# Leaving out the memset behind the last six row gathers

## What was changed

The memset is left out behind the gathers of the last two chunks, of two tiles and of one tile: four and two gathers. With ten chunks the condition holds for chunks 1 to 7, so 42 memsets remain of 48. Gathers, their order, and the waits for what they land are as they were.

```diff
                             bass.IndirectOffsetOnAxis(ap=idx[:, n:n + 1], axis=0),
                         ).then_inc(s_landed[c], 16)
-                        if c > 0:
+                        if 0 < c < len(CHUNKS) - 2:
                             need(pool, s_space, spaces)
                             spaces += 1
                             pool.memset(spacer[:], 0.0).then_inc(s_space, 1)
```

## What the kernel has to compute

```python
e = jnp.stack([tbl_0[ids[:, 0]], tbl_1[ids[:, 1]],
...
               tbl_25[ids[:, 25]]], axis=1)                  # 2048 x 26 x 64
x = layer_norm(dense_t @ Wd.T, gd, bd)
y = layer_norm(jnp.einsum('bnd,ed->bne', sparse_t, Ws), gs, bs)
y = jnp.einsum('bne,pn->bep', y, Wsi)
y = layer_norm(y, gsi, bsi)
y = jnp.swapaxes(y, 1, 2)
T = jnp.concatenate([x[:, None, :], y], axis=1)
Z = jnp.einsum('bnd,bmd->bnm', T, T)
Zflat = Z[:, TRIL_I, TRIL_J]
out = layer_norm(Zflat @ Wl.T, gl, bl)
...
h = jnp.concatenate([z, r_dense_t], axis=1)
h = jnp.maximum(h @ W_top1 + b_top1, 0.0)
h = jnp.maximum(h @ W_top2 + b_top2, 0.0)
y = h @ W_top3
```

## The kernel as it stood

| what | value |
|---|---|
| time, median of 3 runs | 132.09 us (132.01 to 132.91) |
| the profiled execution's own time | 132.41 us |
| its span on the slowest core, core 6 | 130.5 us (all cores: 128.5 to 130.5) |
| granted TensorE clock, mean of core 6 | 0.922 |
| busy: PE / DVE / ACT / POOL | 92.8 / 68.1 / 60.3 / 77.9 us |
| chain that ended last: POOL / PE / issue / DMA / ACT | 58 / 24 / 8 / 6 / 3% |
| gathers on GpSimd (line 331) | 52, 50.6 us, mean 974 ns |
| memsets on GpSimd (line 338) | 48, 26.1 us, mean 543 ns |

### Its profile

One profiled execution on the slowest core, in us unless ns is written; L12 is line 12 of the kernel. 1 busy time (PEld: TensorE's weight loads), 2 busy tenths in 40 slices (PEclk: granted clock), 3 DMA queues, 4 the chain that ended last, 5 costly groups with the idle time before them and its releaser, 6 DMA issues.

```text
span 130.5 us, 2634 instructions; the slowest of 8 cores (128.5 to 130.5 us)
## 1 busy us (share of the span) xinstructions
PE 92.8 (71%) x995; PEld 57.5 (44%) x995; DVE 68.1 (52%) x176; ACT 60.3 (46%) x157; POOL 77.9 (60%) x107
## 2 busy tenths in 40 slices
PE   0036238950456999887965894797699999997993
PEld 0025102210345655643543643515356756756991
DVE  0499768220152466785996056992667896220000
ACT  3100330029411365747692424862659557845233
POOL 4278898888888888888888888888000000000000
PEclk9999999999555589999999869959999999999999
DMA  3921571115815111110110101001000000000000
GB/s 83 202 84 20 170 277 20 20 20 151 290 23 180 25 20 25 23 25 20 20 25 19 21 18 24 18 18 23 10 0 5 0 5 5 0 0 0 5 0 0
DMA packets 2983, 6.18 MB, mean 47 GB/s; under 512 B 1237, under 2 KB 1494, under 8 KB 2714
## 3 DMA queue, kind: packets, MB, share of 16 engines
q1 hardware_dynamic: 874, 3.61, 8.2%
q0 software_dynamic: 1664, 1.71, 6.7%
q10 hardware_dynamic: 432, 0.69, 2.2%
HBM read 6.01 MB, written 0.00 MB: 46 GB/s over the span
## 4 chain that ended last, share of the span: by engine, by line
POOL 58%; PE 24%; issue 8%; DMA 6%; ACT 3%; DVE 0%; POOLq 0%
POOL rows L331 38%; POOL spacer L338 19%; PE p_c L392 3%; DMA rows<-table_in,idx 3%; DMA ids_sb<-ids_in 3%; PE p_q L452 2%; PE p_c L452 2%; PE p_rt L423 2%; PE p_z L403 2%; ACT zT L728 2%; PE p_m L423 2%; PE p_q L473 2%; PE p_c L473 2%; PE p_z L482 1%; PE p_m L482 1%
## 5 line engine op out<-in xcount | busy, mean ns | idle before, releaser
L331 POOL DMA_INDIRECT rows<-table_in,idx x52 | 50.6, 974 | 12.7 <-issue 9.0
L338 POOL MEMSET spacer<- 128x512 f32 x48 | 26.1, 543 | 0.1
L392 PE MATMUL p_c<-usb,wcg 128*128 128x512 f32 x32 | 20.3, 753 | 0.0
L360 PE MATMUL p_q<-gram,rowsT 128*128 128x128 f32 x52 | 10.7, 350 | 8.1 <-ACT rowsT L651 8.1
L938 DVE TENSOR_TENSOR prod<-p_q,rows 128x384 f32<-128x384 f32 (+3 forms) x10 | 5.0, 503 | 18.4 <-PE p_q L360 13.6
L963 DVE TENSOR_TENSOR tx<-p_c,crstd 128x512 f32<-128x512 f32 x16 | 10.7, 687 | 7.1 <-ACT crstd L683 7.0
L676 ACT ACTIVATE csq<-p_c 128x512 f32<-128x512 f32 x16 | 9.5, 597 | 10.2 <-PE p_c L392 9.9
L360 PEld LDWEIGHTS p_q<-gram,rowsT 128*128 128x128 f32 x52 | 8.5, 239 | 10.9 <-issue 7.2
L957 DVE TENSOR_REDUCE cvar<-csq 128x16 f32<-128x512 f32 x16 | 10.9, 682 | 3.4 <-ACT csq L676 3.2
L377 PE MATMUL p_u<-mix,rows_n 128*64 128x192 f32 (+4 forms) x128 | 11.0, 319 | 2.2 <-DVE rows_n L949 1.7
L699 ACT ACTIVATE zs<-zst 32x80 f32<-32x80 f32 (+1 forms) x32 | 10.7, 335 | 1.8 <-DVE zst L975 1.4
(11 more groups left out here) (133 smaller groups left out, 124.7 us busy)
## 6 DMA issues: line engine op xcount, KB each, us to landing
wl<-wl_in SPq DMA_DIRECT2D x1, 1280.0 KB, 7.0
w<-w_in SPq DMA_DIRECT2D x1, 1280.0 KB
rows<-table_in,idx POOLq DMA_INDIRECT x52, 2.7
w<-w_in SPq DMA_DIRECT2D x1, 512.0 KB
dense_pack<-dense_pack_in SPq DMA_DIRECT2D x1, 384.0 KB
rows_pack<-rows_pack_in ACTq DMA_DIRECT2D x1, 256.0 KB, 3.5
mix_pack<-mix_pack_in ACTq DMA_DIRECT2D x1, 247.0 KB
small_pack<-small_pack_in ACTq DMA_DIRECT2D x1, 172.5 KB
```

What stands on the lines that cost most here:

```text
L331: pool.indirect_dma_start(rows[:, t, h, :], None, A["table"], bass.IndirectOffsetOnAxis(ap=idx[:, n:n + 1], axis=0),).then_inc(s_landed[c] ...
L338: pool.memset(spacer[:], 0.0).then_inc(s_space, 1)
L360: last = pe.matmul(p_q[:, n * P:(n + 1) * P], rowsT[:, n * P:(n + 1) * P], gram[:].rearrange("p a d -> p (a d)"), start=True, stop=True)
L392: pe.matmul(p_c[h][:], wcg[:], usb[h][:], start=True, stop=True).then_inc(s_c_in, 1)
```

## On the chip

Change in run time: +1.8%.

| | before | changed |
|---|---|---|
| time, median | 132.05 us (4 runs, 131.97 to 132.91) | 134.84 us (4 runs, 134.10 to 138.75; two more 136.20 and 136.27) |
| ratio of the compared runs | | 1.0177, 95% interval 1.0111 to 1.0244 |
| span in the profile, median of cores 0 to 3 / 4 to 7 | 129.0 / 129.4 us | 133.4 / 128.2 us |

The changed kernel is slower by 1.8%. The comparisons leave out runs in which single cores were disturbed; in the profile that follows this holds for cores 0 and 1, so core 3 is read, whose 132.8 us lies within what the compared runs show for that die (130.7 to 133.2 us).

The account below looks back on a forecast made before the run. GpSimd's chain of gathers was taken as the bound, TensorE following in order. Five memsets at 0.41 us bring the last gather 2.0 us earlier: 130.1 us, or 130.9 if the two-tile chunk lands no earlier; middle 130.5, range 129.7 to 132.1.

Parts of the forecast that it names:

- Each memset left out buys 0.41 us, five of them 2.0 us: GpSimd's last gathers: pitch falls from 1.66 to 1.25 us, so the last starts 2.0 us earlier, near 87.7.
- TensorE waits for both chunks and follows by 1.1 to 2.0 us; what is gained stays, 130.1 to 130.9 us: TensorE's last transposes: waits of 1.13 and 1.22 us shrink; 130.1 us if the two-tile chunk lands earlier, otherwise 130.9.
- Five memsets lie between gathers and are a cost of 0.41 us each, nothing more: Last six gathers: of six memsets removed, five delay awaited gathers; each 0.54 us memset gives way to a longer gap.
- If it is slower, then because gathers back to back land later, 6.6 us behind the issue: Final gathers: landing after 6.6 instead of 3.68 us, last at 94.3, kernel 133.0 us; slower by over 1%: chance 0.10.

Follow-up runs that it names:

- repetition: The changed kernel again with no edit, beside the kernel before in alternation: 135.65 us (134.94 to 136.08), ratio 1.0269.

## Review

### Why the prediction was wrong

The main cause: with the memsets gone, the last gathers follow one another every 1.22 to 1.25 us instead of 1.66, and on all four cores of one die TensorE's semaphore increments are then held until about 2 us behind the last gather. The kernel went from 132.05 to 134.84 us. VectorE started on a finished product 5.3 us late on core 3 (84.59 to 89.86 us); in a repetition the four cores waited 5.3 to 6.0 us at that place. With the last gathers earlier but at the old pitch, by leaving out four memsets near the start (the last one 1.4 us earlier on core 6), no such wait appeared there and the kernel took 129.4 to 129.7 us.

- *Each memset left out buys 0.41 us, five of them 2.0 us.* Right: the pitch fell to 1.22 to 1.25 us, and the last gather, forecast near 87.7 us, started at 87.0 to 88.1.
- *TensorE waits for both chunks and follows by 1.1 to 2.0 us; what is gained stays, 130.1 to 130.9 us.* Right in kind on one die, and smaller: its cores' median span fell from 129.4 to 128.2 us, in the repetition from 129.0 to 128.3 (the middle of its runs; 1.2 to 2.0 us were forecast), and from the last transpose to the end it took 37.1 us before and after. But the kernel's time is that of the slowest core.
- *Five memsets lie between gathers and are a cost of 0.41 us each, nothing more.* This is the step that failed. The prediction took a memset whose output nothing reads for pure delay on GpSimd's chain, and priced gathers by when they land. It didn't ask what gathers at a closer pitch do to the other engines. The traced cost is 4.7 us between a core of the die that holds and one of the other: last transposes at 95.64 against 90.98 us, spans of 132.8 against 128.1 us. Of this, 3.1 us are the held increments and 1.5 us matmuls at the lower clock behind them.
- *If it is slower, then because gathers back to back land later, 6.6 us behind the issue.* Not so: on the core that lost, the transposes of the two-tile chunk started at 86.97 us, 2.4 us after that chunk's last gather was issued at 84.59. The data came in time; word of finished matmuls didn't.

The page before had the gathers without memset only at 5 to 11 us, where TensorE has little to report; leaving out four more memsets there, up to 17 us, did no harm either. That stretch was a fair sample of the pitch and none of the side effect.

The trace before did show the side effect in small, at the old pitch of 1.66 us, and the prediction did not read it. On core 6 the 32 small products are done at 89.36 + 0.46 = 89.82 us, and ScalarE, which waits for them, starts at 91.22:

```profile
89.36 0.46 PE L403 MATMUL p_z<-tx 128*32 128x34 f32 x32
...
91.22 0.27 ACT L669 ACTIVATE tx<-xT 128x32 f32<-128x32 f32 x1 [1.37 <-PE p_z L403]
```

What is shown is the pitch as the cause and held increments as the way. With a one-column memset that leaves the pitch at 1.25 us, VectorE waited 5.5 to 5.7 us on three cores; with 128 columns (1.34 us) 5.3 to 5.7, with 320 columns (1.50 us) 0.6 to 4.3. Without any memset an increment was held for 34 us and the kernel took 161.2 us. What the gathers fill up is not shown. The traces have one hint. The die that holds is each time the one whose cores lack records of landed increments: 648 to 708 on each core of die 0 and 955 to 981 on die 1 in the changed kernel, 170 to 279 and 970 to 984 without any memset, and on another chip the other die both lacked them and held. The lack marks the die and not the long hold: the kernel before has it too (609 to 762 on cores 4 to 7, 959 to 974 on cores 0 to 3), and so has the one without the four memsets near the start. On the die with the lack, increments are late at 1.66 us already, by up to 3.0 us where the records are complete, and mostly those of the 32 small products; on the other die by at most 0.6.

The Trainium skill, page "DMA: Bandwidth & Descriptors", section "Why a DMA increments its semaphore by 16 and not by 1", says that all 16 DMA engines add one each for a DMA that GpSimd issues; the trace of core 4 agrees, with 48 such records in most stretches of 5 us, in which three gathers start. So each gather is a burst of 16 increments beside TensorE's. The Trainium skill, page "VectorE: DVE Perf Modes", section "The TRN2 errata", advises that "Kernels with dense on-completion semaphore increments from multiple engines should space them"; it speaks of a deadlock, and here it is a hold that ends (at 89.84 us on core 3). The Trainium skill's page "NOTIFIC — the notification-queue block", section 7.1, says that the block that writes records pushes back on its producers when its inner queue is full. By that rule the hold could come from recording. No run here shows whether it does, as none is without it: each has spans and clocks of its cores. Whether the increments, the gathers' descriptors or the recording fill the path stays open.

### What to carry to other kernels

Before an instruction that produces nothing is taken out, ask what it keeps apart, and look at the other engines' waits, not only at the chain it lies on. Where gathers run beside an engine that posts many increments, their pitch is a setting to be tried. Here the long waits were absent at 1.66 us, present but without a clear cost at 1.50 us, and cost 1.8 to 2.9% with six gathers at 1.34 us or less; whether a pitch wider than 1.66 us would gain is not shown. Leaving out memsets ahead of 17 us, where TensorE was busy for less than half of the time, took 1.5 to 1.9 us off the dies' median spans. Read both dies: the median core of one gained 1.2 us from this change while the kernel lost 2.8.

### What was not expected of the hardware

- Two dies with the same program part by 38 us: without any memset, medians of 157.8 and 119.3 us.
- Which die it is differs from chip to chip: cores 0 to 3 on one, cores 4 to 7 on another.
- An increment can reach its semaphore 34 us after the matmul that makes it (44.3 to 78.5 us), while GpSimd's gathers run on undisturbed at 1.25 us.
- While increments were held, matmuls were also issued slowly: 32 small products took 2.9 us instead of 0.46.
- Even with a memset behind every gather, increments of TensorE came up to 3.0 us late on one die (core 7 of the kernel before), and at most 0.6 us late on the other.
